# Register loads taken one by one in the walk of the second edge layer, and one power for two units

**Profile.** The page is one execution under the profiler, slowest core; times in us unless marked ns, Lnnn a source line. Parts: engine busy times, 40 slices in busy tenths (PEclk is TensorE's granted clock), DMA queues, the critical chain, the costliest instruction groups (busy, mean ns, idle before and its releaser), DMA issues. The chain is left out here.

```text
span 2565.8 us, 53578 instructions
## 1 busy us (share of the span) xinstructions
PE 1911.9 (75%) x9897; PEld 1415.4 (55%) x9926; DVE 1822.5 (71%) x7368; ACT 1291.5 (50%) x4815; POOL 1423.9 (55%) x1409
## 2 busy tenths in 40 slices
PE   4436788784599898898998246676676667769998
PEld 3324555553366666666666234444444444449998
DVE  6687788886799888888898035555555555657787
ACT  1101222221388887788788355555543333008888
POOL 1088777788056565555567688888875543001111
PEclk7567666676699888888898555666767776675555
DMA  6845555555345555555564323444443333239998
GB/s 240 335 80 108 110 119 114 108 108 70 97 141 172 155 158 161 152 160 160 155 171 141 75 65 91 95 102 109 106 114 97 94 97 85 71 100 281 305 307 274
DMA packets 331229, 364.59 MB, mean 142 GB/s; under 512 B 96585, under 2 KB 238231, under 8 KB 329191
## 3 DMA queue, kind: packets, MB, share of 16 engines
q1 hardware_dynamic: 224151, 259.96, 33.8%
q0 software_dynamic: 52928, 63.19, 12.7%
q10 hardware_dynamic: 53904, 39.21, 5.0%
HBM read 205.02 MB, written 157.16 MB: 141 GB/s over the span
## 5 line engine op out<-in xcount | busy, mean ns | idle before, releaser
L1349 POOL DMA_INDIRECT rec<-up_edge_s,up_put x392 | 411.3, 1049 | 341.1 <-issue 245.2
L1639 POOL DMA_INDIRECT l_raw<-node_msg,l_raw x392 | 406.5, 1037 | 112.9 <-issue 103.3
L1796 ACT ACTIVATE l_msgs<-l_raw,l_inv_len 128x193 f32<-128x193 f32 x392 | 146.5, 445 | 371.5 <-POOL l_inv_len L1647 149.9
L1746 PE MATMUL ps_b<-l_msgs,l_hots 128*128 x392 | 174.1, 542 | 205.4 <-DVE l_sums L1682 203.8
L409 POOL DMA_INDIRECT sum<-l_combined,l_put x144 | 250.9, 1743 | 56.2 <-issue 51.2
L398 POOL DMA_INDIRECT l_taken<-child_proj,l_take x148 | 164.4, 1111 | 157.1 <-DVE l_take L878 112.3
L1746 PEld LDWEIGHTS ps_b<-l_msgs,l_hots 128*128 128x128 f32 x392 | 88.8, 280 | 283.3 <-issue 282.8
L1682 DVE SCALAR_TENSOR_TENSOR l_sums<-l_sums,keep,ps_b 128x194 f32 x196 | 81.7, 417 | 200.5 <-issue 131.9
L1746 PE MATMUL ps_a<-l_msgs,l_hots 128*128 x392 | 154.3, 490 | 77.0 <-DVE l_hots L1672 46.1
L379 PE MATMUL ps_sum<-l_taken,l_marks 128*128 128x128 bf16 x1080 | 109.7, 293 | 129.8 <-DMA l_taken<-child_proj,l_take 129.8
L1947 PE MATMUL ps_sum<-we_s,out_edge_t 65*128 65x128 f32 x784 | 187.0, 417 | 0.0
(11 more groups left out here) (293 smaller groups left out, 5305.6 us busy)
## 6 DMA issues: line engine op xcount, KB each, us to landing
sum<-l_sums SPq DMA_DIRECT2D x98, 388.0 KB
out_s_s<-sum SPq DMA_DIRECT2D x98, 388.0 KB, 4.8
node_msg<-up_msg_s SPq DMA_DIRECT2D x98, 258.0 KB
sum<-zeros_big ACTq DMA_DIRECT2D x14, 1792.0 KB, 9.2
up_x_s<-in_x SPq DMA_DIRECT2D x98, 256.0 KB, 2.9
up_s_s<-sum SPq DMA_DIRECT2D x98, 256.0 KB
out<-out_res_s SPq DMA_DIRECT2D x98, 256.0 KB, 3.7
up_edge_s<-in_edges SPq DMA_DIRECT2D x98, 132.0 KB
```

The lines of the kernel that those rows point to most:

```text
L1349: nc.gpsimd.indirect_dma_start(rec[:, :], bass.IndirectOffsetOnAxis(ap=put[:, u.c4, k:k + 1], axis=0), edge_s[:, u.c4, k * RW:(k + 1) * RW ...
L1639: nc.gpsimd.indirect_dma_start(raw[:, u.c, k, 0:TW], None, node_msg[:, :], bass.IndirectOffsetOnAxis(ap=raw[:, u.c, k, TW + EC:TW + EC + 1 ...
L1746: nc.tensor.matmul(step_banks[c % 4][:, 0:MW], hots[:, h % 2, c, :], msgs[:, bass.ds(slots[c], MW)], start=True, stop=True).then_inc(step_ ...
L1796: nc.scalar.activation(msgs[:, (u.c * G + k) * MW:(u.c * G + k) * MW + TW + EC], raw[:, u.c, k, 0:TW + EC], ACT.Copy, scale=inv_len[:, u.c ...
```

**Old kernel.**

| | before |
|---|---|
| time, median of 3 runs | 2550.21 us (2544.43 to 2552.18) |
| profiled execution, its own time | 2567.53 us |
| its span in the trace | 2565.8 us |
| TensorE busy | 1911.9 us (75%) |
| VectorE busy | 1822.5 us (71%) |
| GpSimd busy | 1423.9 us (55%) |
| ScalarE busy | 1291.5 us (50%) |
| first and last start of a sum of the walk (L1682) | 1473.4 and 2296.7 us |
| mean granted TensorE clock, share of full speed | 0.708 |

**Task.**

```python
h = jnp.maximum(_layernorm(x, axis=-1), 0.0)
row, col = (edge_index[0], edge_index[1])        # src, dst
msg = jnp.concatenate([h[row], edge_attr], axis=1)   # 128 + 64 wide
msg = l2_normalize(msg, axis=1)
sums = jax.ops.segment_sum(msg, col, num_segments=n_nodes)
counts = jax.ops.segment_sum(jnp.ones((msg.shape[0],)), col, num_segments=n_nodes)
agg = sums / jnp.maximum(counts, 1.0)[:, None]
out = agg @ W.T + b
x = x + l2_normalize(out, axis=1)
```

**Patch.** On VectorE and TensorE the loads for the next group are no longer taken all at once after the fifth step. VectorE loads the number for its stores after the second sum, that for its tiles after the third, four slots between the `hot` of the next group and the fourth sum, and one slot after each of the last sums; at the end of a `turn` nothing is loaded ahead, as before, and its head loads all of the first group's. TensorE loads one slot after each multiplication. GpSimd takes the power for two units in one instruction (128x8 instead of 128x4) in every second step, and its gathers, the records' fetch and ScalarE's lengths run one unit further ahead; ScalarE waits for pairs.

```diff
@@ -65,6 +65,7 @@
 RING = 16
 MSG_RING = 32
 KCOLS = 7
+BEHIND_HOT = 4
 assert STEPS % TURN == 0 and P * KCOLS >= STEPS and 2 * UNIT * HI == NP
 WIDE = 8
 RES = 4
@@ -1584,7 +1585,7 @@
             raw = pb("raw", [P, WIDE, G, RAW])
             over, minus_eps, plus_eps = pb("over", [P, 2, G]), pb("minus_eps", [P, 1]), pb("plus_eps", [P, 1])
             squares = pb("squares", [P, 2, G, EC + 1])
-            len2, inv_len, minus_half = pb("len2", [P, 4, G]), pb("inv_len", [P, 4, G]), pb("minus_half", [P, G])
+            len2, inv_len, minus_half = pb("len2", [P, 4, G]), pb("inv_len", [P, 4, G]), pb("minus_half", [P, 2 * G])
             msgs = pb("msgs", [P, MSG_RING * MW])
             first_nodes, nodes = pb("first_nodes", [P, STEPS]), pb("nodes", [P, 2, HALF])
             same = pb("same", [P, STEPS])
@@ -1630,7 +1631,7 @@
                 pool.wait_ge(set_up, 1)
 
                 def step(at):
-                    if u := at.ahead(3):
+                    if u := at.ahead(4):
                         if due(u.n):
                             pool.wait_ge(msg_ready, (u.r - 7) * G)
                         pool.wait_ge(rec_in[u.c], u.n * 16 + 16)
@@ -1641,13 +1642,15 @@
                                 bass.IndirectOffsetOnAxis(
                                     ap=raw[:, u.c, k, TW + EC:TW + EC + 1].bitcast(I32), axis=0)
                             ).then_inc(got[u.c], 16)
-                    if u := at.ahead(0):
+                    if (u := at.ahead(0)) and u.c % 2 and due(u.r):
                         pool.wait_ge(squared, u.r + 1)
                         pool.nop(nofuse=True)
-                        nc.gpsimd.tensor_tensor(inv_len[:, u.c4, :], len2[:, u.c4, :], minus_half[:, :],
-                                                ALU.pow).then_inc(inv_ready, 1)
-
-                run_units(pool, step, 3, 6, WIDE)
+                        nc.gpsimd.tensor_tensor(
+                            inv_len[:, u.c4 - 1:u.c4 + 1, :].rearrange("p u k -> p (u k)"),
+                            len2[:, u.c4 - 1:u.c4 + 1, :].rearrange("p u k -> p (u k)"), minus_half[:, :],
+                            ALU.pow).then_inc(inv_ready, 1)
+
+                run_units(pool, step, 4, 6, WIDE)
 
             @block.vector
             def _(dve):
@@ -1691,23 +1694,26 @@
                 def tiles_by(g):
                     return dve.value_load(tiles_due[0:1, bass.ds(g, 1)], min_val=1, max_val=TILES)
 
-                def plan(g, last=False):
+                def stores_by(g):
+                    return dve.value_load(stores_due[0:1, bass.ds(g, 1)], min_val=1, max_val=UNITS)
+
+                def some_slots(g, part):
                     _, slots = nc.values_load_multi_w_load_instructions(
-                        sum_slots[:, bass.ds(g, 1), :].rearrange("a g c -> a (g c)"),
+                        sum_slots[:, bass.ds(g, 1), part].rearrange("a g c -> a (g c)"),
                         engines=[mybir.EngineType.DVE], min_val=0, max_val=(RING - 1) * MW,
                         skip_runtime_bounds_check_because="a slot is a bucket's number modulo the ring")
-                    stores = dve.value_load(stores_due[0:1, bass.ds(g, 1)], min_val=1, max_val=UNITS)
-                    return slots, stores, None if last else tiles_by(g + 1)
+                    return list(slots)
 
                 fill(0, 0, tiles_by(0))
                 relate(0, 0)
                 hot(0, 0)
 
                 def turn(n, end=False):
-                    now = plan(n * ROUND)
+                    stores, tiles = stores_by(n * ROUND), tiles_by(n * ROUND + 1)
+                    slots = some_slots(n * ROUND, slice(0, HALF))
                     for h in range(ROUND):
-                        g, last = n * ROUND + h, end and h == ROUND - 1
-                        slots, stores, tiles = now
+                        g, last, more = n * ROUND + h, end and h == ROUND - 1, h + 1 < ROUND
+                        next_slots = []
                         dve.wait_ge(stored, stores)
                         dve.nop(nofuse=True)
                         for c in range(HALF):
@@ -1717,9 +1723,16 @@
                                 relate(g + 1, 1 - h % 2)
                             if c == 3 and not last:
                                 hot(g + 1, 1 - h % 2)
+                            if more and c == 3:
+                                next_slots += some_slots(g + 1, slice(0, BEHIND_HOT))
                             sum_step(g * HALF + c, c, slots[c])
-                            if c == 4 and h + 1 < ROUND:
-                                now = plan(g + 1, end and h + 2 == ROUND)
+                            if more and c == 1:
+                                stores = stores_by(g + 1)
+                            if more and c == 2 and not (end and h + 2 == ROUND):
+                                tiles = tiles_by(g + 1 + 1)
+                            if more and c > 2 and len(next_slots) < HALF:
+                                next_slots += some_slots(g + 1, slice(len(next_slots), len(next_slots) + 1))
+                        slots = next_slots
 
                 turn(0)
                 with dve.Fori(1, STEPS // TURN - 1) as n:
@@ -1728,17 +1741,17 @@
 
             @block.tensor
             def _(pe):
-                def plan(g):
+                def some_slots(g, part):
                     _, slots = nc.values_load_multi_w_load_instructions(
-                        msg_slots[:, bass.ds(g, 1), :].rearrange("a g c -> a (g c)"),
+                        msg_slots[:, bass.ds(g, 1), part].rearrange("a g c -> a (g c)"),
                         engines=[mybir.EngineType.PE], min_val=0, max_val=(MSG_RING - 1) * MW,
                         skip_runtime_bounds_check_because="a slot is a tile's number modulo the ring")
-                    return slots
+                    return list(slots)
 
                 def turn(n):
-                    now = plan(n * ROUND)
+                    slots = some_slots(n * ROUND, slice(0, HALF))
                     for h in range(ROUND):
-                        g, slots = n * ROUND + h, now
+                        g, next_slots = n * ROUND + h, []
                         pe.wait_ge(hot_ready, g + 1)
                         for c in range(HALF):
                             if due(g * HALF + c - 3):
@@ -1746,8 +1759,9 @@
                             nc.tensor.matmul(step_banks[c % 4][:, 0:MW], hots[:, h % 2, c, :],
                                              msgs[:, bass.ds(slots[c], MW)],
                                              start=True, stop=True).then_inc(step_done, 1)
-                            if c == 4 and h + 1 < ROUND:
-                                now = plan(g + 1)
+                            if h + 1 < ROUND:
+                                next_slots += some_slots(g + 1, slice(c, c + 1))
+                        slots = next_slots
 
                 turn(0)
                 with pe.Fori(1, STEPS // TURN) as n:
@@ -1755,14 +1769,17 @@
 
             @block.scalar
             def _(act):
+                def pairs(u, d):
+                    return u.n * (WIDE // 2) + (u.c + d) // 2 + 1
+
                 def step(at):
-                    if u := at.ahead(5):
+                    if u := at.ahead(6):
                         if due(u.n):
                             act.wait_ge(msg_ready, (u.r - 7) * G)
                         act.dma_start(raw[:, u.c, :, TW:RAW], rec[:, :].rearrange(
                             "(g p k) d -> g p k d", p=P, k=G)[bass.ds(u.r, 1)].rearrange(
                                 "a p k d -> (a p) k d")).then_inc(rec_in[u.c], 16)
-                    if u := at.ahead(1):
+                    if u := at.ahead(2):
                         _, steps = nc.values_load_multi_w_load_instructions(
                             first_steps[:, bass.ds(u.r, 1), :].rearrange("a g c -> a (g c)"),
                             engines=[mybir.EngineType.Activation], min_val=0, max_val=STEPS - 1,
@@ -1775,7 +1792,7 @@
                         ins.then_inc(named, 1)
                         act.wait_ge(got[u.c], (u.n + 1) * 16 * G)
                         if due(u.n4):
-                            act.wait_ge(inv_ready, u.r - 3)
+                            act.wait_ge(inv_ready, pairs(u, -4))
                         for k in range(G):
                             ins = nc.scalar.activation(squares[:, u.c2, k, :], raw[:, u.c, k, D:D + EC + 1],
                                                        ACT.Square, accum_out=len2[:, u.c4, k:k + 1])
@@ -1790,14 +1807,14 @@
                         if due(u.r - 7):
                             act.wait_ge(step_done, act.value_load(steps_due[0:1, bass.ds(u.r - 8, 1)],
                                                                   min_val=1, max_val=STEPS))
-                        act.wait_ge(inv_ready, u.r + 1)
+                        act.wait_ge(inv_ready, pairs(u, 0))
                         act.wait_ge(named, u.r + 1)
```

(2 more changed lines are left out.)

**Forecast.** Messages bound the walk first (46 units, 271 us), then VectorE (514 steps, 396 us); with 25 us of start and turn heads 692 us against 835. Taking 15 us off the gain gave 2422 us, range 2385 to 2480.

**Effect.** The kernel now needs 0.71% less time.

| | before | after |
|---|---|---|
| time, median of 10 runs each | 2551.0 us (2544.43 to 2565.83) | 2534.63 us (2525.81 to 2546.49) |
| ratio to before, 95% interval | | 0.9929 (0.9904 to 0.9955) |
| span of the profiled execution | 2565.8 us | 2529.1 us |
| first sum to last sum of the walk, starts | 1473.5 to 2296.7: 823.2 us | 1462.3 to 2260.2: 797.9 us |
| last sum to the end | 269.1 us | 268.9 us |

The ratio is 18 us in 2551. The two spans differ by more, 36.7 us, but not because of the change: in the traces the walk's stage begins (GpSimd's first `iota` of it) at 1436.9 us before and at 1417.8 us after, and the stages ahead of it are the same code. From that `iota` to the end it is 1128.9 us before and 1111.3 us after, 17.6 us less, which agrees with the timed 18.

The account below looks back on a forecast made before the run.

Parts of the forecast that it names:

- the 180 us that I had counted as removed: In the second edge layer's walk: idle time before the sum behind the ten register loads, 2.0 of 8.2 us a group.
- The forecast pace: VectorE's part of the walk, after the first 150 us or so: 8.2 us a group falls to about 6.2, 0.77 a step.
- At about 0.2 us each, so they should hide: VectorE's register loads, moved behind `hots` (1.22 us) and sums (0.42 us), should hide, removing 2.0 us a group.
- What bounds the walk: Messages from GpSimd bind the first 150 us or so at 6.2 us a unit, then VectorE at 8.2 us a group.
- to the 46th unit: Messages would bind the faster walk to about the 46th unit instead of the 25th, 271 us at 5.9 us a unit.
- The power for two units: GpSimd does half as many powers, 128x8 estimated at 1.6 us; a unit goes from 6.2 to about 5.9 us.
- TensorE's single loads: In the walk after the messages' part, TensorE is up to four steps ahead, so its single loads cost nothing.
- The sum itself: Walk time: 271 us plus 396 us plus 25 us, about 692 us; the same sum gives about 835 us before.
- The way to the other side: Queued loads hold up the next sum or multiplication, 0.2 us at nearly every step, 157 us: 2560 us; slower 0.03.

**Why the prediction was wrong.**

The prediction was 2422 us (2385 to 2480); the kernel took 2534.6 us, ratio 0.9929 (0.9904 to 0.9955). The direction held; of the forecast gain of 128 us some 18 came. Below, the *distance* is the time from the start of one of VectorE's sums to the start of the next, of which a group has eight; `relate` and `hot` are the two VectorE instructions that make the next group's one-hot matrices, ahead of the third and the fourth sum.

**The main cause.** Two loads of single values, each of which holds VectorE's instruction queue for 0.70 us, now stand ahead of `relate` and `hot`, which nothing had delayed before. The change removed one idle stretch of VectorE in each group of eight steps and made several smaller ones. In the middle of the walk the distance that held ten register loads fell from 2.46 to 0.74 us. The distances that now hold the two value loads (the numbers for the stores and for the tiles) rose from 0.64 to 1.19 and from 1.47 to 2.04 us, and two more rose by 0.10 and 0.09: the medians add up to 7.36 us a group instead of 7.77. Over the whole walk the first of these distances lost 163 us together, not far from the 180 us that I had counted as removed; but the two with value loads grew by 103 us, the two others by 24, and the first in the group, where messages are waited for, by 9, so the walk lost only 25 us (823.2 to 797.9). The forecast pace, 8.2 us a group going to 6.2, has the turn heads in it; the same figure, from the five middle turns of 14 groups, went from 8.22 (115.1 us a turn) to 7.96 (111.4).

**"At about 0.2 us each, so they should hide" was the step that failed**, twice over. First the price: I divided a stretch of ten loads by ten. But eight of them were one queue instruction of 0.60 us, and a value alone takes 0.31 us (rows of the kernel before, the slots' line and the load of the tiles' number):

```profile
L1695 DVEq TENSOR_LOAD <-step_plan x98: 593/604/1060, 1471.0 to 2288.8; - x98
...
L1692 DVEq TENSOR_LOAD <-tiles_due x98: 298/307/983, 1441.0 to 2282.7; - x98
```

A value that is checked against bounds, as these two are, also takes 0.19 us of register arithmetic, 0.02 us of assertion and in the loop 0.04 us of address: 0.56 us of instructions, and 0.70 us from the first of them to the next in the queue. So in the kernel before the two values held the queue for 0.70 and 0.71 us (medians in the loop), the eight slots all together for 0.74 us. Taken apart, the slots hold it for more time than together: one load of four (0.36 us) and four of one (0.31 us each) in place of one of 0.60.

Second, the place: behind a running sum of 0.42 us there are not 0.42 us to hide in. `relate` and `hot` wait for nothing new and used to start 0.33 us after the sum's start, before it ended; a load ahead of them shows for the most part (0.55 and 0.57 us of its 0.70). Ahead of a sum, which waits for the one before it and starts 0.64 us after it, the load of one slot (0.31 us and 0.07 of arithmetic) shows as 0.10. Behind the 1.22 us of `hot` a load of eight slots shows as nothing.

The runs show it from both sides. With all eight slots loaded behind `hot` the kernel took 2510.6 us, and with the two values also moved from ahead of `relate` and `hot` to behind the fifth and sixth sum 2488.9 us (ratio 0.9745, 0.9711 to 0.9779), with `relate` and `hot` back at their old places. The walk itself went from 797.9 to 771.1 and 740.6 us.

**What bounds the walk** was read rightly: after the first turn it is VectorE. The first 14 groups, where messages bind, took 147.4 us before and 147.7 after: the distances that held the loads lost 20 us there (28.9 to 9.0), and the waits for messages, in the first distance of each group, took back 10 of them (52.0 to 62.0), the value loads the rest. That messages would bind much longer, to the 46th unit, never came to be tested, because the walk never got that fast; in the fastest kernel the second turn took 107.3 us against 101.4 for the third, which is a sign of it and not more.

**The power for two units** was priced about rightly (1.6 us estimated, 1.67 measured) and its effect wrongly: I gave it 0.3 us a unit in the stretch that messages bind, and left out what it does to the start. Alone it made the kernel slower, 2563.3 us (ratio 1.006, 1.0031 to 1.0089): the walk stayed at 822.8 us, and its first sum came 44.6 us instead of 36.6 us into the stage, because the first power now stands behind 24 gathers instead of 16. With the loads alone the kernel took 2530.2 us (0.9915, 0.9886 to 0.9944). The changed kernel's trace adds up the same way: 25.3 us less walk, 8 us later start, 17.6 us net.

**TensorE's single loads** cost nothing, as forecast: with that part undone the kernel took 2533.7 us.

**The sum itself** was loose by some 12 us: for the kernel before it gave 835 us of walk, which the prediction calls "as measured", where 823 were measured, and the gain was taken from 835.

**The way to the other side** named the right mechanism, a load that holds up what comes after it in the queue, but as a tail: slower had a chance of 0.03, and the range left out a gain as small as the measured one. Its own terms, 180 us removed and 157 us given back from 2550, make 2527 and not the 2560 it states; with the 8 us by which the first sum comes later they make 2535, what was measured. That is close in part by luck, for the cost was not 0.2 us at every step but 0.55 us at two of eight and 0.10 at two more. The evidence was at hand: in the trace of the kernel before, `relate` and `hot` have no idle time ahead of them, so a long load put there had to show.

**What to carry to other kernels.**

Before moving a register load behind a running instruction, look up in the rows of the engine's queue how long the load holds the queue, bounds check and address arithmetic included, and compare that not with the running instruction but with the time until the next one could start. Put loads ahead of instructions that wait anyway or behind the longest one, and take many values in one load rather than each alone. A cheaper step on an engine that feeds a pipeline can be worth nothing (here 0.4 us of a walk of 823), and grouping units and running further ahead can make the first result later (here 8 us).

**What the runs showed of the hardware that I had not expected.**

- The load of eight neighbouring values into registers took 604 ns, of four 358 ns and of one value 305 to 308 ns (medians, VectorE's queue): four cost hardly more than one. All have a tail; those of one and four values, in one row here, go up to 1.15 us:

```profile
L1701 DVEq TENSOR_LOAD <-step_plan x462: 298/309/1151, 1461.1 to 2254.7; - x154
L1701 DVEq FUSED_REGOPS  x330: 65/65/81, 1608.9 to 2157.4; - x165
```

- The second of these rows, the address arithmetic, occurs only inside the loop; the first and last turn are unrolled. One instruction of 40 ns for each sum occurs only there too:

```profile
L1681 DVEq ALU_OP  x560: 40/40/40, 1609.7 to 2164.0; - x187
```

- In the unrolled turns the single slot loads show as nothing (0.62 us between sums, median, 0.74 in the loop), and the second distance, with the value load ahead of `relate`, is 0.86 us instead of 1.19. The queue's rows account for it: there the slot load alone stands between two sums and is over before the queue would wait for the sum's end, some 0.45 us after its start; in the loop the two arithmetic instructions, 65 and 40 ns with their gaps, push it beyond. In the second distance four of 40 ns are missing, each 0.07 to 0.09 us with its gap. The last turn gained 7.1 us, a middle one 3.7 on average.
- The walk's stage begins between 1413.6 and 1436.9 us in the profiled executions, although all kernels share the stages before it. Spans of single profiles are therefore compared here from the start of the stage, not from zero.
